# Graph attention layer, fp32 by split products: last additions placed ahead of batch 30's normalisation, which moves to ScalarE; low part of x of batch 2 placed ahead of q's and k's

**Trace summary.** The page is one execution under the profiler, slowest core; times in us unless marked ns, Lnnn a source line. Parts: engine busy times, 40 slices in busy tenths (PEclk is TensorE's granted clock), DMA queues, the critical chain, the costliest instruction groups (busy, mean ns, idle before and its releaser), DMA issues.

```text
span 590.4 us, 15275 instructions
## 1 busy us (share of the span) xinstructions
PE 580.8 (98%) x4843; PEld 535.3 (91%) x4843; DVE 462.8 (78%) x1607; ACT 423.4 (72%) x1261; POOL 472.8 (80%) x419
## 2 busy tenths in 40 slices
PE   9999999999999999999999999999999999999995
PEld 8989999999999999999999999999999999999974
DVE  6669777788777798777797777887777887777976
ACT  6887786677786677776677776677866777866780
POOL 0799788888788987888878888887888878889682
PEclk9999999999999999999999999999999999999998
DMA  8346466565555575555665555665656655565662
GB/s 253 89 124 157 118 165 160 160 177 145 147 160 158 159 181 138 152 158 159 163 162 152 153 159 158 171 147 151 161 159 159 179 140 151 151 168 135 170 177 80
DMA packets 69975, 91.56 MB, mean 155 GB/s; under 512 B 10304, under 2 KB 65856, under 8 KB 69952
## 3 DMA queue, kind: packets, MB, share of 16 engines
q1 hardware_dynamic: 69952, 91.27, 58.6%
HBM read 29.89 MB, written 12.58 MB: 72 GB/s over the span
## 4 chain that ended last, share of the span: by engine, by line
PE 97%; DVE 1%; POOL 1%; issue 0%; ACT 0%; POOLq 0%; DVEq 0%
PE bank_s L285 53%; PE bank_c L285 16%; PE bank_c L346 14%; PE bank_s L329 12%; PE bank_s L366 1%; PE bank_s L425 0%; PE bank_c L432 0%; PE bank_s L432 0%; POOL xT_lo L793 0%; DVE stats L662 0%; DVE y L657 0%; DVE probs L626 0%; POOL qk_lo L821 0%; POOL rstd L815 0%; DVE ctx_lo L638 0%
## 5 line engine op out<-in xcount | busy, mean ns | idle before, releaser
L809 POOL TENSOR_TENSOR probs<-probs,inv 128x512 f32<-128x512 f32 x192 | 197.9, 1040 | 88.1 <-DVE inv L633 85.0
L626 DVE CUSTOM_DVE_ANT_0 probs<-bank_s,mask 128x256 f32<-128x256 f32 x384 | 141.5, 419 | 99.9 <-PE bank_s L329 99.9
L486 ACT ACTIVATE probs<-probs,least 128x256 f32<-128x256 f32 x384 | 190.7, 515 | 1.0 <-DVE least L626 0.8
L821 POOL TENSOR_TENSOR qk_lo<-qk,qk_hi 128x512 fp32r<-128x512 f32 x93 | 122.8, 1344 | 4.2 <-ACT qk_hi L512 4.1
L646 DVE STREAM_TRANSPOSE blocks<-probs 128x512 f32<-128x512 f32 x186 | 124.5, 693 | 0.0
L503 ACT ACTIVATE qk<-bank_s,bcol 128x256 f32<-128x256 f32 x96 | 45.7, 476 | 105.8 <-PE bank_s L285 105.7
L346 PE MATMUL bank_c<-probsT,v 128*64 128x256 f32 x720 | 84.3, 383 | 0.0
L285 PE MATMUL bank_s<-xT_lo,wk_hi 128*128 128x256 f32 x288 | 80.5, 280 | 0.0
L285 PE MATMUL bank_s<-xT_hi,wk_hi 128*128 128x256 f32 x288 | 80.5, 279 | 0.0
L285 PE MATMUL bank_s<-xT_lo,wq_hi 128*128 128x256 f32 x288 | 80.4, 280 | 0.0
L285 PE MATMUL bank_s<-xT_hi,wk_lo 128*128 128x256 f32 x288 | 80.4, 279 | 0.0
(11 more groups left out here) (83 smaller groups left out, 1441.5 us busy)
## 6 DMA issues: line engine op xcount, KB each, us to landing
probsT<-blocks SPq DMA_DIRECT2D x480, 96.0 KB, 2.1
xT_raw<-xT_dram SPq DMA_DIRECT2D x32, 384.0 KB, 3.1
resid<-x_dram SPq DMA_DIRECT2D x32, 384.0 KB, 4.6
out_dram<-y SPq DMA_DIRECT2D x31, 384.0 KB, 4.9
adj_in<-adj_dram SPq DMA_DIRECT2D x32, 64.0 KB, 2.7
blocks<-blocks SPq DMA_DIRECT2D x16, 96.0 KB, 2.1
wq_raw<-wq_dram SPq DMA_DIRECT2D x3, 192.0 KB, 4.1
wk_raw<-wk_dram SPq DMA_DIRECT2D x3, 192.0 KB, 3.8
```

Of the source, the lines that this page charges most:

```text
L486: e = act.activation(probs[:, h, j, :], probs[:, h, j, :], ACT.Exp, bias=least[:, h, j:j + 1], scale=-1.0, accum_out=total[:, h, j:j + 1])
L626: m = dve.tensor_tensor_reduce(probs[:, h, j, :], score_bank(h, par)[:, j * T:(j + 1) * T], mask[par][:, j, :], -SCALE, LEAST_START, ALU.a ...
L809: pool.tensor_tensor(probs[:, h], probs[:, h], inv[:, h, :].unsqueeze(2).to_broadcast((P, J, T)), ALU.mult).then_inc(probs_done[h], 1)
L821: pool.tensor_tensor(qk_lo[:, c], qk[:, c], qk_hi[:, c].bitcast(F32), ALU.subtract).then_inc(qk_done[c], 1)
```

**Timings so far.**

| what | value |
|---|---|
| time, median of 3 (lowest, highest) | 593.18 us (592.73, 593.26) |
| the profiled execution | 592.59 us, span 590.4 us |
| busy share of TensorE, GpSimd, VectorE, ScalarE | 98%, 80%, 78%, 72% |
| the chain that ended last | TensorE 97%, VectorE 1%, GpSimd 1% |
| idle time of TensorE ahead of v of batch 2 | 0.91 us |
| granted TensorE clock, mean of the span | 0.997 |
| issue to landing of the last two stores (batch 31) | 1.9 us each |

**Task.**

```python
q = _heads(x @ Wq + bq)
k = _heads(x @ Wk + bk)
v = _heads(x @ Wv + bv)
scores = jnp.einsum('bhqd,bhkd->bhqk', q, k) / np.sqrt(64)
probs = jax.nn.softmax(scores + jnp.where(adj, 0.0, NEG)[:, None], axis=-1)
ctx = jnp.einsum('bhqk,bhkd->bhqd', probs, v)
ctx = ctx.transpose(0, 2, 1, 3).reshape(32, 256, 384)
out = _layernorm(x + ctx @ Wf + bf, axis=-1)     # no scale, no shift, eps 1e-5
```

**Patch.** In the opening, ScalarE rounds x of batch 2 ahead of q and k of batch 1, no longer behind their first part, and GpSimd makes the low part of x of batch 2 ahead of the three of q and k. At the end, VectorE no longer normalises batch 30: it goes on to the additions and the statistics of batch 31. GpSimd computes -mean * rstd for batch 30, and ScalarE normalises it as y * rstd + that. Mean and rstd of batch 30 get tensors of their own, and its store waits for ScalarE.

```diff
--- before.py
+++ after.py
@@ -97,6 +97,9 @@
         minus_half = sb("minus_half", [P, 1])
         rstd = sb("rstd", [P, J])
 
+        late_mean, late_rstd = sb("late_mean", [P, J, 2]), sb("late_rstd", [P, J])
+        late_shift = sb("late_shift", [P, J])
+
 
         bank_s = [bank(f"bank_s{i}") for i in range(HEADS)]
         bank_c = bank("bank_c", 2)
@@ -129,7 +132,9 @@
 
         x_lo_done, resid_done = sem("x_lo_done"), sem("resid_done")
         probs_done, qk_done = sems("probs_done", HEADS), sems("qk_done", C)
-        rstd_done = sems("rstd_done", J)
+        rstd_done, shift_done = sems("rstd_done", J), sems("shift_done", J)
+
+        late_normed = sems("late_normed", J)
 
         def wait(engine, semaphore, batches, apart=False):
 
@@ -209,7 +214,11 @@
                              ).then_inc(w_in[i], 16)
 
             def store(n, par):
-                wait(sp, normed[J - 1], n + 1, apart=True)
+                if isinstance(n, int) and n == B - 2:
+                    for j in range(J):
+                        sp.wait_ge(late_normed[j], 1)
+                else:
+                    wait(sp, normed[J - 1], n + 1, apart=True)
                 sp.dma_start(out[bass.ds(n, 1)].rearrange("b (j p) d -> p (b j) d", p=P), y[par][:]
                              ).then_inc(stored[par], 16)
 
@@ -266,7 +275,7 @@
             store(n - 2, n % 2)
             store(n - 1, 1 - n % 2)
             for j in range(J):
-                sp.wait_ge(normed[j], B)
+                sp.wait_ge(normed[j], B - 1)
                 sp.dma_start(out[n:n + 1].rearrange("b (j p) d -> p (b j) d", p=P)[:, j], y[n % 2][:, j]
                              ).then_inc(stored[n % 2], 16)
             sp.wait_ge(stored[0], 16 * (B // 2))
@@ -541,11 +550,10 @@
                 exps(0, 4)
                 exps(0, 5)
                 copy_v(0, 1, 0)
+                x_high(2, 0)
                 for c in range(C):
                     qk_out(1, c, 1)
                     qk_high(1, c)
-                    if c == 0:
-                        x_high(2, 0)
                 for j in range(J):
                     copy_v(1, j, 1)
                 high(F_PART, f_w_hi_done)
@@ -598,6 +606,11 @@
                 for part in range(2):
                     late_ctx_high(part)
 
+                for j in range(J):
+                    act.wait_ge(shift_done[j], 1)
+                    act.activation(y[1 - n % 2][:, j, :], y[1 - n % 2][:, j, :], ACT.Identity,
+                                   bias=late_shift[:, j:j + 1], scale=late_rstd[:, j:j + 1]).then_inc(late_normed[j], 1)
+
             opening()
             run(act, slot)
             end()
@@ -661,9 +674,13 @@
                 wait(dve, y_done[j], n + 1)
                 dve.bn_stats(stats[:, j, :], y[par][:, j, :]).then_inc(stats_done[j], 1)
                 wait(dve, stats_done[j], n + 1, apart=True)
-                dve.bn_aggr(mean_var[:, j, :], stats[:, j, :]).then_inc(mean_done[j], 1)
+                of = late_mean if isinstance(n, int) and n == B - 2 else mean_var
+                dve.bn_aggr(of[:, j, :], stats[:, j, :]).then_inc(mean_done[j], 1)
                 wait(dve, mean_done[j], n + 1)
-                dve.tensor_scalar(var_eps[:, j:j + 1], mean_var[:, j, 1:2], EPS, None, ALU.add
+                if isinstance(n, int) and n == B - 1:
+
+                    dve.wait_ge(rstd_done[j], n)
+                dve.tensor_scalar(var_eps[:, j:j + 1], of[:, j, 1:2], EPS, None, ALU.add
                                   ).then_inc(var_done[j], 1)
 
             def normalise(n, j, par):
@@ -775,8 +792,6 @@
                     add_resid(n - 1, j, old)
                     layer_norm(n - 1, j, old)
                 for j in range(J):
-                    normalise(n - 1, j, old)
-                for j in range(J):
                     add_resid(n, j, par)
                     layer_norm(n, j, par)
                 for j in range(J):
@@ -812,7 +827,8 @@
 
             def inv_std(n, j):
                 wait(pool, var_done[j], n + 1)
-                pool.tensor_tensor(rstd[:, j:j + 1], var_eps[:, j:j + 1], minus_half[:], ALU.pow
+                to = late_rstd if isinstance(n, int) and n == B - 2 else rstd
+                pool.tensor_tensor(to[:, j:j + 1], var_eps[:, j:j + 1], minus_half[:], ALU.pow
                                    ).then_inc(rstd_done[j], 1)
 
             def qk_low(n, c):
@@ -829,9 +845,7 @@
                 if has(s):
                     for h in range(HEADS):
                         divide(s, h)
-
-                first = isinstance(s, int) and s == 0
-                if has(s + 2) and not first:
+                if has(s + 2):
                     x_low(s + 2, par)
                 if has(s - 2):
                     for j in range(J):
@@ -839,8 +853,6 @@
                 if has(s + 1):
                     for c in range(C):
                         qk_low(s + 1, c)
-                if first:
-                    x_low(s + 2, par)
                 if isinstance(s, int) and s == 1:
                     f_w_low()
 
@@ -857,9 +869,13 @@
                 inv_std(n - 2, j)
             add_bias(n - 1, 1 - n % 2)
             add_bias(n, n % 2)
-            for m in (n - 1, n):
-                for j in range(J):
-                    inv_std(m, j)
+            for j in range(J):
+                inv_std(n - 1, j)
+                pool.wait_ge(rstd_done[j], n)
+                pool.tensor_scalar(late_shift[:, j:j + 1], late_mean[:, j, 0:1], late_rstd[:, j:j + 1], -1.0,
+                                   ALU.mult, ALU.mult).then_inc(shift_done[j], 1)
+            for j in range(J):
+                inv_std(n, j)
 
 
 _SHAPE = (B, T, H)
```

**Predicted.** TensorE's work was taken as the bound (97% of the chain that ended last), so only its idle time or work behind its last matmul counts. 0.9 + 1.05 = 1.95 us takes 593.18 to 591.2 us; range 590.7 to 592.0.

**After the run.** Change in run time: -0.34%.

The kernel after the change took 590.89 us (median of 7 runs, 590.47 to 591.60) against 592.93 us before (7 runs, 592.45 to 593.46). The ratio is 0.9966, 95% interval 0.9954 to 0.9977: about 2.0 us less (interval 1.4 to 2.7 us). The profiled execution's span is 588.9 us (590.4 before); TensorE, GpSimd, VectorE and ScalarE are busy for 99%, 81%, 79% and 72% of it.

What follows compares the result with a forecast made beforehand.

Steps and rivals of the forecast that it cites:

- The opening's gain: Ahead of v of batch 2: moving GpSimd's low part of x earlier removes TensorE's idle time, about 0.9 us.
- Nothing takes it back: From 33 us to the end's products: TensorE shows only one 1.1 us wait on another engine, so the opening's gain should stay.
- The strongest case on the other side: Next two batches and end: 0.9 us paid back, last stores collide, longer instruction lists cost 0.4 us net; 593.6 us.
- The end's gain: After TensorE's last matmul: VectorE's second addition of batch 31 starts at 584.13 instead of 585.19, 1.06 us earlier.
- GpSimd and ScalarE have room for their part: At the end: two small GpSimd operations fit between its powers, and ScalarE was idle.
- The store of batch 30: At the end: goes out some 0.7 us later, at about 584.5, and lands before the last stores.

**Why the prediction was right.**

The forecast was 591.2 us, 1.95 us less, from two gains of 0.9 and 1.05 us; measured were 590.89 us and a ratio of 0.9966 (0.9954 to 0.9977), 2.0 us less. The main cause is that two delays are gone from the path to the end. TensorE no longer waits 0.9 us ahead of v of batch 2, and at the end VectorE no longer normalises batch 30 in front of the additions of batch 31, which brings everything behind the last matmul forward by 1.06 us. Each gain stands by itself. With the end changed alone the kernel took 591.93 us (ratio 0.9984, 0.9975 to 0.9992), with the opening changed alone 592.02 us (0.9990, 0.9981 to 0.9998), against 592.78 us for the kernel before on the same chip. By the ratios that is 0.95 and 0.6 us, 1.5 in all, and their intervals reach up to 1.5 and 1.1 us.

- **The opening's gain, forecast at 0.9 us: right.** The claim was that TensorE's 0.91 us of idle time ahead of v of batch 2 existed only because three low parts of q and k stood ahead of x's on GpSimd, and that the subtraction would fit into GpSimd's waits for ScalarE, from about 23.3 to 25.1 us. With the opening alone it ran from 23.29 to 25.15 us, the third low part of q and k started at 28.42 us as before, GpSimd's waits for ScalarE ahead of the three shrank from 2.60 to 0.60 us, and the stretch from the first scores to v of batch 2 fell from 19.21 to 18.31 us.
- **Nothing takes it back: right.** From v of batch 2 to the last matmul it is 552.09 us before and 552.08 after, and in that stretch TensorE shows no wait for GpSimd. The strongest case on the other side was that GpSimd, nearly gapless for two batches, would make it wait, and that the last stores would collide. Neither came: from the last normalisation to the end it takes 2.80 us, 2.84 before.
- **What the prediction left out: ScalarE's half of the opening.** It said that x's subtraction stood late only because of its place in GpSimd's queue, and could start at about 23.3 us. But in the kernel before, ScalarE had x's high part ready only at 24.84 us (24.01 + 0.83), so the start at 23.3 needs ScalarE's new order as well, which the change has and the prediction never named. With GpSimd's order changed alone and ScalarE still rounding x behind q's and k's first part, the kernel took 592.77 us (1.0004, 0.9996 to 1.0013): GpSimd waited 1.48 us for x's high part, and TensorE stalled 0.85 us in the scores instead of 0.91 ahead of v. The forecast gain came out right because the change held both moves.
- **The end's gain, forecast at 1.06 us for the second addition: right.** The addition was to start 0.39 us after the last matmul's start, as soon as the matmul was done; it started 0.38 us after it (1.45 before), and the last normalisation came 2.76 us after it (3.82 before). In the kernel before, VectorE spent 1.31 us (582.41 to 583.72) on two normalisations and a 0.44 us wait for GpSimd's power in front of these additions. Not all of that is gained, since the additions can't run ahead of TensorE's products: both additions now follow the last matmul of their half by 0.04 us. That the second one could follow at once also needed VectorE to be done with the first half in time. It was, with about 0.12 us to spare, an estimate from the distance between its last step of the first half and the second addition (0.19 us, against 0.07 where nothing held the addition up). The prediction never worked this out; there it was lucky.
- **GpSimd and ScalarE have room for their part: right.** GpSimd's product took 0.27 us and ended before the next power was asked for, ScalarE's normalisation 0.71 us on an engine that had waited 0.86 us. The Trainium skill, "ScalarE: Activation LUTs", section "What ACT_TABLE_LOAD costs", gives 186 ns plus 0.833 ns a column, and about 93 ns for each operand that is a column of scale or bias; an estimate by it is 186 + 2 x 93 + 0.833 x 384 = 692 ns. The trace's 0.71 us agrees.
- **The store of batch 30: a small miss that cost nothing.** It was to go out some 0.7 us later; against the last matmul's start it went out 0.57 us after it instead of 0.09, so 0.48 us later, and it was still 1.8 us ahead of the first store of batch 31 (583.91 and 585.69 us). The last two stores landed 1.9 us after issue, as before. How much this margin matters was not in the prediction. With VectorE normalising batch 30 after the additions, so that its store went out beside those of batch 31, the last normalisation came 0.80 us earlier than before, but from there to the end it took 0.85 us more, as the DMA engines were full and the last store landed 2.6 us after its issue instead of 1.9, and the kernel took 592.64 us (0.9999, 0.9991 to 1.0008). ScalarE's part is therefore not a detail: with VectorE normalising batch 30 in this place, the reordering gives nothing. Other places for that work on VectorE were not tried.
- **The small distance to 591.2 us** (0.3 us) is no larger than the spread of the runs. Most of it is the starting point: the forecast counted from 593.18 us, and the kernel before took 592.93 us beside the kernel after. The stretches that the change touches are 0.87 (19.21 to 18.34) and 1.06 us shorter, 1.93 us in all. Before the first scores, untouched by the change, the six profiled kernels differ by up to 0.8 us, and between the two at hand by 0.5 us (12.44 and 12.92), which alone brings their spans to 1.5 us apart.

**What to carry to other kernels.**

On an engine that serves a full TensorE, put the work that isn't gated by the last result into the time in which it waits for another engine, but move its producer along with it, or the wait only changes its place. At the end of a kernel, work that keeps an engine from following the last matmul at once is paid for in time (here 1.07 us of 1.31). Move it to an idle engine rather than behind that operation if a large store hangs on it: here the late store shared the full DMA engines with the last ones and took back 0.85 us. Where a change is worth a fifth of a per cent, compare stretches between anchors in the trace beside the times: stretches that an edit left alone agreed within 0.05 us here (0.07 for the last, known to 0.1 us), where repeated runs differ by about 1 us.

**What the runs showed of the hardware.**

- Three stores of 768 KB together issued within 1.5 us ran at 352 and 367 GB/s with the DMA engines full; the last ones took 2.5 to 2.6 us to land, against 1.9 us where the large store was issued 1.8 us ahead.
- A stall of TensorE within a row of small products cost about 0.10 us beyond the wait, both times that it was seen: the group behind the restart came 0.22 us later instead of 0.12. The same 0.22 us stands where TensorE goes over from v's products to the scores (29.11 to 29.33 us), with no wait noted.
- The first scores started at 12.4 to 13.2 us in six kernels whose instructions up to there are the same. In five of them the chain goes there over the first loads: with the opening alone the load of x took 3.19 us (first scores at 12.44), with GpSimd's order alone 3.95 us (13.20); in the kernel after it was a load of wk with 4.42 us (12.92). In the kernel before (12.44) the chain touches no load, so the spread is not explained in full.
